# A two-layer graph network and slice attention on one core: fp16 halves for the projections of both layers, rows turned by DMA, and the x W_r rows stored by ACT's queue

### What is the reference?

```python
def _sage_conv(x, src, dst, W_proj, b_proj, W_l, b_l, W_r):
    n = x.shape[0]                                 # 3125 rows of 256; all weights are 256 x 256
    xp = jax.nn.relu(x @ W_proj + b_proj)
    msg_sum = jax.ops.segment_sum(xp[src], dst, num_segments=n)    # 53125 edges, dst sorted
    cnt = jax.ops.segment_sum(jnp.ones_like(dst, dtype=x.dtype), dst, num_segments=n)
    aggr = msg_sum / jnp.maximum(cnt, 1.0)[:, None]
    out = aggr @ W_l + b_l + x @ W_r
    norm = jnp.linalg.norm(out, axis=-1, keepdims=True)
    return out / jnp.maximum(norm, EPS)
# h = relu(_sage_conv(layernorm(x), ..., layer 1)); x = x + _sage_conv(h, ..., layer 2); x = x + attention(layernorm(x))
```

### Which lines change?

x and h rows are split into an fp16 high half (ACT) and an fp16 low half (VectorE in the first front, GpSimd for some of its tiles and for all of layer 2's). One DMA transpose on SyncE's queue turns both halves of a tile. W_proj and W_r are scaled by 64 and split in the same way (layer 2's go through a DRAM scratch); a projection is three fp16 products (high-high, high-low, low-high) for each half of the 256 channels. The factor is undone where the results are read. In the first front ACT's queue stores the x W_r rows. The edge search's steps come earlier in VectorE's order at the start; in layer 2's front there is one buffer for y halves and one for x W_r rows, except for the last tiles, and the last tile's front lies behind the first piece of layer 2's sums. Layer 2's h is kept 64 times larger.

```diff
-        wp = sb("wp", [P, KC, C])
-        wr = sb("wr", [P, KC, C])
+        wp = sb("wp", [P, 2, KC, C], F16)
+        wr = sb("wr", [P, 2, KC, C], F16)
...
-        hT = r.take([P, 2, KC, TN])
+        hT = r.take([P, 2, 2 * KC, P], F16)
+        halves = r.take([P, 2, 2 * C], F16)
...
+    TERMS = (0, 0), (0, 1), (1, 0)
...
# SyncE
-            def store_xr(n, par):
-                sp.wait_ge(xr_ready[0], n + 1)
-                load_rows(xr_dram[bass.ds(n, 1)].rearrange("a p c -> p (a c)"), xr_o[:, par, :], xr_stored[0][par])
+            def turn(k, n, par):
+                sp.wait_ge(lows_ready, T * k + n + 1)
+                if n >= 2:
+                    sp.wait_ge(xr_done[k], n - 1)
+                sp.dma_start_transpose(hT[:, par], halves[:, par]).then_inc(hT_in[par], 16)
...
+            for n in range(2, T):
+                if n + 2 < T:
+                    sp.wait_ge(xn_ready, n + 1)
+                    load_x(n + 2, n % 2)
+                turn(0, n, n % 2)
...
+            for piece, (t0, t1) in enumerate(PIECES):
+                sp.wait_ge(y_half_stored[0], 16 * t1)
+                load_rows(y[0:TN, t0:t1, :], y_all[:, t0:t1, :], y_in2[piece])
+                for n in ((EARLIER + 2, EARLIER + 3), (LAST,), ())[piece]:
+                    turn(1, n, n % 2)
...
# GpSimd
+            def row_lows(k, n, par, src):
+                pool.wait_ge(highs_ready, T * k + n + 1)
+                if k == 0:
+                    pool.wait_ge(lows_ready, n)
+                pool.tensor_tensor(halves[0:TN, par, C:2 * C], src, halves[0:TN, par, 0:C], ALU.subtract).then_inc(lows_ready, 1)
...
# TensorE
-            def turn(k, n, src):
-                pe.wait_ge((xn_ready, h_ready)[k], n + 1)
-                if not isinstance(n, int) or n >= 1:
-                    pe.wait_ge(hT_ready[k], n)
-                for kc in range(KC):
-                    last = pe.transpose(ps[:, 4, kc * TN:(kc + 1) * TN], src[:, kc * P:(kc + 1) * P], ident[0:TN, 0:TN])
-                last.then_inc(x_turned[k], 1)
...
                 for mc in range(KC):
-                    for kc in range(KC):
-                        last = pe.matmul(ps[:, 5, mc * TN:(mc + 1) * TN], wp[:, kc, mc * P:(mc + 1) * P], hT[:, par, kc, :],
-                                         start=(kc == 0), stop=(kc == 1))
+                    steps = [(a, b, kc) for kc in range(KC) for a, b in TERMS]
+                    for a, b, kc in steps:
+                        last = pe.matmul(ps[:, 5, mc * TN:(mc + 1) * TN], wp[:, b, kc, mc * P:(mc + 1) * P], hT[:, par, a * KC + kc, 0:TN],
+                                         start=(a, b, kc) == steps[0], stop=(a, b, kc) == steps[-1])
...
-                for kc in range(KC):
-                    last = pe.matmul(ps[0:TN, 7, 0:C], hT[:, par, kc, :], wr[:, kc, :], start=(kc == 0), stop=(kc == 1))
+                for a, b, kc in steps:
+                    last = pe.matmul(ps[0:TN, 7, 0:C], hT[:, par, a * KC + kc, 0:TN], wr[:, b, kc, :],
+                                     start=(a, b, kc) == steps[0], stop=(a, b, kc) == steps[-1])
...
# ACT
+            def rows_high(k, n, par, half_n, src):
+                act.wait_ge((xn_ready, h_ready)[k], n + 1)
+                if k or not isinstance(n, int) or n >= 2:
+                    act.wait_ge(hT_in[par], turns(k, half_n, par))
+                act.activation(halves[0:TN, par, 0:C], src, ACT.Copy).then_inc(highs_ready, 1)
...
+            def store_xr(n, par):
+                act.wait_ge(xr_ready[0], n + 1)
+                to = xr_dram[bass.ds(n, 1)].rearrange("a p c -> p (a c)")
+                for first, end in ((0, SPLIT), (SPLIT, TN)):
+                    act.dma_start(to[first:end], xr_o[first:end, par, :]).then_inc(xr_stored[0][par], 16)
...
# VectorE, front(n)
                 if not isinstance(n, int) or n + 2 < T:
                     row_moments(n + 2, par)
+                if not isinstance(n, int) or n + 1 < T:
+                    row_lows(n + 1, 1 - par)
...
# VectorE, start
-            front(0, 0, 2)
-            dve.wait_ge(weights_in, 16 * 5)
-            front(1, 1, 2)
-            dve.wait_ge(consts, 4)
+            row_lows(0, 0)
+            weight_lows(0, [(w[:, 0], w[:, 1]) for w in (wp, wr)])
+            dve.wait_ge(consts, 5)
 
             dve.wait_ge(row_in, 16)
...
+            front(0, 0, 2)
+            dve.wait_ge(weights_in, 16 * 3)
+            front(1, 1, 2)
```

More of the change, by code:

```diff
@@ L91, in bass_gnn_ffn_kernel @@
     LEAD = 12
-    TURN_AT, PROJECT_AT, WL_AT = 14, 18, 23
-    LAST_AT = [8, 12, 16, 21]
+    HALVES_AT, PROJECT_AT, WL_AT = 14, 9, 17
+    UNIT = 64.0
+    UNDO = 1 / UNIT, 1 / UNIT ** 2
+    TERMS = (0, 0), (0, 1), (1, 0)
+    LOWS_BY_POOL = [n for n in range(T) if n >= 11 and n not in (20, 21)]
     EARLY = T - 6
@@ L249, in bass_gnn_ffn_kernel @@
         bxs_parts = r.take([1, 3, HG], BF16)
+        w_raw = r.take([P, 4, KC, C])
+        w2_half = r.take([P, 2, 2, KC, C], F16)
         r = over_work()
@@ L456, in _ @@
             load_x(1, 1)
-            load_layer(Wp1, Wr1, Wl1, bp1, bl1, weights_in)
+            load_weights(w_raw[:, 0], Wp1, w_raw_in[0])
+            load_weights(w_raw[:, 1], Wr1, w_raw_in[0])
+            load_weights(wl[:, :, :], Wl1, weights_in)
+            load_biases(bp1, bl1, weights_in)
+            sp.wait_ge(xn_ready, 1)
+            load_x(2, 0)
+            sp.wait_ge(consts, 1)
+            turn(0, 0, 0)
             sp.dma_start(temp, temperature.rearrange("a h b c -> a (h b c)")).then_inc(fold_in, 16)
@@ L462, in _ @@
             sp.dma_start(bsl, b_slice.rearrange("(a g) -> a g", a=1)).then_inc(fold_in, 16)
-            sp.wait_ge(xn_ready, 1)
-            load_x(2, 0)
             sp.wait_ge(xn_ready, 2)
             load_x(3, 1)
[L467 to L481, removed]
+            turn(0, 1, 1)
+            load_weights(w_raw[:, 2], Wp2, w_raw_in[1])
+            load_weights(w_raw[:, 3], Wr2, w_raw_in[1])
+            for n in range(2, T):
[3 more added lines that the diff above has]
+                turn(0, n, n % 2)
             def load_xr(k, n, j, first, chunk=0):
@@ L501, in _, with next_tiles @@
             sp.wait_ge(xpT_ready[0], T)
-            load_layer(Wp2, Wr2, Wl2, bp2, bl2, w2_in)
-            with sp.Fori(1, CH) as ch:
+            sp.wait_ge(w2_stored, 16)
+            for m, w in enumerate((wp, wr)):
+                sp.dma_start(w[:, :, :, :], w2_dram[m]).then_inc(w2_in, 16)
+            load_weights(wl[:, :, :], Wl2, w2_in)
+            load_biases(bp2, bl2, w2_in)
+            def next_tiles(ch):
                 for j in range(CT):
+                    turn(1, CT * (ch - 1) + j, j % 2)
                     load_xr(0, CT * ch + j, j, False)
+            for ch in range(1, CH):
+                next_tiles(ch)
+            turn(1, EARLIER, 0)
             load_xr(0, LAST, 0, False)
+            turn(1, EARLIER + 1, 1)
             sp.wait_ge(agg_done[0], T)
             y_all = y2_dram.rearrange("(t p) c -> p t c", p=TN)
[L511 to L514, removed]
+            for piece, (t0, t1) in enumerate(PIECES):
[3 more added lines that the diff above has]
+                    turn(1, n, n % 2)
             def load_res(n, j, first):
@@ L522, in _ @@
                 load_res(j, j, True)
-            sp.wait_ge(xr_stored[1][1], 16 * (T // 2))
-            for j in range(1, CT):
+            sp.wait_ge(lows_ready, 2 * T)
+            sp.wait_ge(xr_stored[1][0], 16 * (EARLIER + 2))
+            for j in range(CT):
                 load_xr(1, j, j, True)
-            sp.wait_ge(xr_stored[1][0], 16 * (T // 2 + 1))
-            sp.wait_ge(x_turned[1], T)
-            load_xr(1, 0, 0, True)
+            sp.wait_ge(xr_stored[1][1], 16 * 3)
             load_rows(last_o, xr2_dram[LAST], last_in)
@@ L637, in _, with front_lows @@
                 pool.indirect_dma_start(win_s[:, i, :], None, src_1, at).then_inc(win_in, 16)
+            def row_lows(k, n, par, src):
[3 more added lines that the diff above has]
+                pool.tensor_tensor(halves[0:TN, par, C:2 * C], src, halves[0:TN, par, 0:C], ALU.subtract).then_inc(lows_ready, 1)
+            def front_lows(*tiles):
+                for n in tiles:
+                    if n in LOWS_BY_POOL:
+                        row_lows(0, n, n % 2, xn[:, n % 2, :])
             pool.wait_ge(fold_ready, 2)
@@ L743, in store_2, with store_xr, next_tiles @@
+            def store_xr(n):
                 pool.wait_ge(xr_ready[1], n + 1)
-                pool.dma_start(xr2_dram[bass.ds(n, 1)].rearrange("a p c -> p (a c)"), xr_o[:, par, :]).then_inc(xr_stored[1][par], 16)
+                even = isinstance(n, int) and n >= EARLIER and n % 2 == 0
+                pool.dma_start(xr2_dram[bass.ds(n, 1)].rearrange("a p c -> p (a c)"), xr_o[:, int(even), :]
+                               ).then_inc(xr_stored[1][even], 16)
+            def next_tiles(ch):
+                for j in range(CT):
```

(129 more changed lines are left out.)

316 lines of the change are left out of this document (177 added, 139 removed).

### What does the profiler show before the change?

How to read it: one execution, slowest core, us unless ns; L and a number is a source line. 1 busy time by engine, 2 the same in 40 slices (tenths; PEclk the granted TensorE clock), 3 DMA queues, 4 the chain that set the end, 5 groups by cost and what they waited for, 6 DMA issues and landing times. The chain is left out here.

```text
span 631.3 us, 13284 instructions
## 1 busy us (share of the span) xinstructions
PE 597.1 (95%) x3806; PEld 444.9 (70%) x3806; DVE 374.8 (59%) x1038; ACT 285.6 (45%) x636; POOL 144.6 (23%) x202
## 2 busy tenths in 40 slices
PE   3988979899999999999999999999999999799898
PEld 2966868667777777777777766666666666577798
DVE  2848957777676676665742214323557889696432
ACT  2324646677676666666653201010135465663200
POOL 3184020000011010110111201101313466786000
PEclk9979998999999999999999999999999999799999
DMA  6333361300111111111111762123434345367165
GB/s 152 83 79 93 87 74 43 107 2 27 32 51 32 44 41 32 49 41 32 50 26 49 187 174 79 42 74 97 123 87 113 70 104 114 82 159 125 43 193 165
DMA packets 69767, 51.41 MB, mean 81 GB/s; under 512 B 35851, under 2 KB 66434, under 8 KB 69654
## 3 DMA queue, kind: packets, MB, share of 16 engines
q1 hardware_dynamic: 60699, 36.29, 23.3%
q0 software_dynamic: 5168, 11.31, 7.4%
q10 hardware_dynamic: 3850, 3.20, 1.6%
HBM read 27.63 MB, written 16.54 MB: 70 GB/s over the span
## 5 line engine op out<-in xcount | busy, mean ns | idle before, releaser
L950 PE MATMUL ps<-y,adj 125*125 125x512 f16 x1250 | 303.3, 379 | 1.7 <-ACT adj L1281 1.7
L950 PEld LDWEIGHTS ps<-y,adj 125*125 125x125 f16 (+1 forms) x1250 | 159.8, 136 | 75.5 <-ACT adj L1281 1.9
L1281 ACT ACTIVATE adj<-ps 128x500 f16<-128x500 f32 (+1 forms) x156 | 117.7, 758 | 58.4 <-PE ps L888 57.5
L1720 DVE SCALAR_TENSOR_TENSOR work<-ps,rcnt,work 125x256 f32<-125x256 f32 x100 | 48.2, 482 | 76.4 <-PE ps L950 42.8
L1551 DVE TENSOR_TENSOR work<-work,low_t 128x512 f16<-128x512 f16 x157 | 66.0, 421 | 23.9 <-PE ps L888 21.9
L888 PEld LDWEIGHTS ps<-work 128*128 128x128 f16 x628 | 49.4, 98 | 29.7 <-DVE work L1552 0.7
L741 POOL DMA_DIRECT2D y_scratch<-work x24 | 12.9, 537 | 247.9 <-DVE work L1519 247.9
L1552 DVE TENSOR_TENSOR work<-work,key_t 128x500 f16<-128x500 f16 x157 | 64.7, 412 | 0.0
L888 PE MATMUL ps<-work 128*128 128x125 f16 x628 | 62.3, 221 | 0.1
L1311 ACT ACTIVATE ps<-work 125x256 f32<-125x256 f32 x50 | 20.3, 405 | 92.4 <-DVE work L1720 92.4
L868 PE MATMUL ps<-wl,work 128*125 128x256 f32 x200 | 56.1, 405 | 5.4 <-DVE y L1519 4.9
(11 more groups left out here) (208 smaller groups left out, 686.0 us busy)
## 6 DMA issues: line engine op xcount, KB each, us to landing
work<-in_x SPq DMA_DIRECT2D x50, 112.0 KB
work<-xr_scratch SPq DMA_DIRECT2D x50, 112.0 KB
adj<-x_scratch SPq DMA_DIRECT2D x50, 112.0 KB
xr_scratch<-work POOLq DMA_DIRECT2D x25, 125.0 KB, 2.3
x_scratch<-work POOLq DMA_DIRECT2D x25, 125.0 KB, 2.2
y_scratch<-work POOLq DMA_DIRECT2D x24, 125.0 KB, 2.2
xr_scratch<-work SPq DMA_DIRECT2D x25, 112.0 KB
out<-adj ACTq DMA_DIRECT2D x25, 112.0 KB
```

The lines of the kernel that those rows point to most:

```text
L950: last = pe.matmul(ps[0:TN, j % AGG_BANKS[k], :], adj[0:TN, t, bass.ds(TN * n, TN)], y[0:TN, t, :], start=(t == 0), stop=(t == LAST))
L1281: act.activation(adj[:, :, bass.ds(g * SUB * D5, SUB * D5)].rearrange("p s (q d) -> p q s d", q=SUB), ps[:, BANK[q % GC], 0:SUB * KEYS].re ...
L1720: last = dve.scalar_tensor_tensor(out=o, in0=ps[0:TN, j % AGG_BANKS[k], half * C:(half + 1) * C], scalar=rcnt[0:TN, bass.ds(n, 1)], in1=o, ...
```

### What were the times without the change?

| | |
|---|---|
| median of 3 runs | 632.22 us (632.18 to 633.0) |
| the profiled execution's own time | 633.19 us |
| its span | 631.3 us |
| busy: PE / PEld / DVE | 597.1 (95%) / 444.9 (70%) / 374.8 us (59%) |
| busy: ACT / POOL | 285.6 (45%) / 144.6 us (23%) |
| DMA | 51.41 MB, mean 81 GB/s |

### Did it help?

Change in run time: +1.1%.

The changed kernel takes 639.58 us (median of four executions, 636.04 to 641.33) against 632.2 us: a ratio of 1.0107, 95% interval 1.0063 to 1.0151, so 7 us slower. The profiled execution is the fastest of the four (636.04 us, span 634.5 us); it accounts for 3.2 us of the loss, and what the slower three add is not in this trace.

What follows compares the result with a forecast made beforehand. TensorE was taken to bound the kernel where the change acts. Layer 2's front saves about 16 us, layer 1's end returns about 4 (net -12), the first front gives -3: sum -15 us, so 617 us, range 603 to 630.

Steps and rivals of the forecast that it cites:

- layer 2's part: Layer 2's front among layer 1's sums, and layer 1's end: about 16 us saved, about 4 us back, net -12 us.
- The first step that failed: First front, before layer 1's sums: 0.4 us gained over some 20 tiles, less 5 us for the start: -3 us.
- The start's term: Start of the first front: waiting for split weights and the edge search was to cost 5 us.
- Layer 2's front saves 0.67 us a tile: Among layer 1's sums: a tile falls from 2.07 to 1.40 us; 25 tiles save about 16 us.
- The second step that failed: End of layer 1: last three tiles' turns queue behind 1 MB pieces of y; TensorE waits about 4 us.
- The other side: Turns 5 us or more, first front 4.8 us a tile, layer 1's end waits 10 us: 638 us; slower 0.10.

### Why was the prediction wrong?

The forecast was 617 us, 15 us faster; the time was 639.58 us, 7.4 us slower than 632.2.

**Main cause.** The change takes work off TensorE, and in the first front TensorE's work was not what set the pace. With the first front put back and only layer 2's front changed, the kernel took 633.76 us, 0.14% over the kernel before by the ratio of means (interval 0.9977 to 1.0050), against 1.07% with both (1.0063 to 1.0151), so about 6 of the 7.4 us are the first front's. And in the kernel before, with 0.67 us of TensorE work left out of each of the first front's 25 tiles (17 us, as much as the change saves) and nothing else touched, layer 1's sums began 2.3 us earlier and the time fell by 0.6%, 3.4 us. The first front by TensorE's time, up to the start of layer 1's sums, in one execution of each:

| first front, us | length | TensorE busy | TensorE idle | VectorE busy | granted clock |
|---|---|---|---|---|---|
| kernel before | 115.4 | 94.6 | 20.8 | 77.1 | 0.94 |
| changed | 123.1 | 83.5 | 39.6 | 84.2 | 0.93 |
| before, with work left out | 113.1 | 83.9 | 29.2 | 78.3 | 0.91 |

The change takes 11.1 us off TensorE's busy time there and adds 18.8 us of idle time (39.6 for 20.8). With work only left out, 10.7 us come off and 8.4 us of idle time are added. The profile before held a sign of this in one stretch, and no proof:

```profile
60.00:75.00 15.00, 13.72 (x89) 11.97 (x88) 14.61 (x71) 8.44 (x27) 0.00 (x0) 1.00 0.27 73
75.00:90.00 15.00, 14.03 (x92) 11.89 (x91) 11.75 (x45) 8.79 (x28) 4.37 (x2) 1.00 0.53 74
```

The first time behind the comma is TensorE's, the third VectorE's. From 60 to 75 us VectorE is at 14.61 of 15 us, fuller than TensorE at 13.72. In the next slice (14.03 and 11.75), and in all other slices of 15 us of the first front, TensorE is the fuller. The edge search shares VectorE with the rows' normalising, the y low halves and the biases, and a row passes several engines before TensorE can use it.

**Where the forecast's 15 us went.** Of the 22.6 us between forecast and time, about 13 lie in layer 2's part, which was to gain 12 us and with the first front put back gained nothing that can be told from none, and about 9 in the first front, which was to gain 3 us and lost 6.

**The first step that failed: the first front gains a little ("0.4 us over some 20 tiles, less 5 us for the start").** From the folding to the turned keys, the kernel before took 39.4 us and the changed one 37.9; from there to the sums 49.8 and 52.3. Together nothing was gained over some 90 us where 8 were forecast, and the start lost 6.7 us (the folding at 32.9 for 26.2 us). The start's term was nearly right in size and the gain was not there. Where the start was mended, with VectorE's old order, the folding came 3.1 us earlier and the keys 0.5. The new path of a row is also longer, as the changed kernel's first tile shows (all engines in order of time):

```profile
7.82 0.41 DVE L1616 TENSOR_SCALAR work<-work 125x256 f32<-125x256 f32 x1
...
9.60 0.40 ACT L1313 ACTIVATE work<-work 125x256 f16<-125x256 f32 x1
...
10.03 0.43 DVE L1643 TENSOR_TENSOR work<-work 125x256 f16<-125x256 f32 x1 [0.67 <-ACT work L1313]
...
10.54 1.32 SPq L462 DMA_TRANSPOSE work<-work  x1
...
15.23 1.42 PE L926 MATMUL ps<-work,wp 128*128 128x125 f16 x12 [6.83 <-DMA work<-work]
```

From the normalising to the first projection it is 7.4 us, 4.7 of them in the turn; in the kernel before it was 4.4 us (6.91 to 11.29). Why the front became slower, and not only no faster, is not settled to a single piece. With the relu put ahead of the next high half on ACT the wait moved to VectorE and the kernel took 640.9 us; with the stores of the x W_r rows back on SyncE's queue it took 639.76; without the rows' low halves 636.12, an interval that overlaps the changed kernel's; with VectorE's old order at the start 638.18. Turning on TensorE instead took 645.21 us, but brought an in-order wait of its own, so the price of the DMA turn alone stays open.

**Layer 2's front saves 0.67 us a tile, as forecast, but by luck, and a part is lost.** The forecast took the old projections and turn at 2.07 us and the new ones at 1.40. The old ones took 1.99 on the mean (the W_proj steps 0.91 and not 0.99) and the new ones 1.32, so two errors of 0.08 cancel. Layer 1's sums with what lies between them shrank by 18.0 us. But 7.9 us of that is only moved: three projections (1.77 each), two W_l products (0.87) and four turns (0.22) of the last tiles used to stand among the sums. Twenty tiles at 0.67 us should have given 13.4 us beside that, and 10.1 are seen; TensorE is idle 2.6 us there for 0.8 before (1.6 us are waits for turns by DMA), the rest is not itemised.

**The second step that failed, and the larger one: the end of layer 1 costs 8 to 11 us, not 4.** The gap between the two layers' sums grew from 8.0 to 17.2 us, 9.2 us, and what follows took 4.2 us more, 3.6 of them the last tile's front (365.63 to 368.14) and a 1.08 us wait of layer 2's sums for ACT. Of these 13.4 us, 5.7 are the moved work at its new price (three projections, two W_l products), so 7.7 are cost. With the first front put back it was 11.7 and 5.4 us more, so 11.4 of cost, and that is all that layer 2's front had saved. The prediction put its 4 us down to turns queued behind 1 MB loads. With two of these turns moved ahead of the loads (first front as before) the gap shrank only from 19.7 to 18.0 us, the whole to 632.11 us. There a relu that TensorE needed (its matmuls had started at 339.65) stood on ACT behind the squares of tile 24, and these behind rows of x W_r whose load was issued at 338.45 and for which VectorE waited 3.31 us. With that relu moved ahead too, the gap was 15.8 us and the whole 631.3 us, neither of the two to be told from the kernel before (0.9964 to 1.0010 and 0.9958 to 1.0012). What stays is four tiles' fronts that nothing overlaps: at 2.19 us each (1.32 and 0.87) 8.8 us.

**TensorE's clock takes a second bite at each wait.** In the changed kernel's gap the granted clock is 0.80, and behind the 2.92 us wait for a relu twelve W_proj steps took 1.21 us to the next start, not 0.66. The Trainium skill (TensorE: Matmul & The Clock Gate, "What's actually happening") tells of two states, 1.2 and 2.4 GHz, the lower after idling; the trace agrees, as the matmuls behind the wait run at about half the rate. None of the terms of the forecast had this price in it.

**The other side.** The sentence on how it could end slower gave turns of 5 us or more, 4.8 us a tile and 638 us. The time is near, the reason is right only in part: the gap at the end of layer 1 did grow by 9.2 us where it had 10, but the median turn landed in 3.1 us.

### What carries over to other kernels?

Before taking work off the fullest engine, cut the span into its stages and ask in each how long that engine waits, and for whom: 95% over the span hid a first front of 115.4 us in which TensorE was idle for 20.8. Busy shares alone do not settle it, since in most slices of that front TensorE was still the fullest engine. The cheapest test is to leave the work out of the old kernel at that stage, with every wait kept; what that saves is an upper mark for what a faster form of the work can save there, and here it was 3.4 of 17 us. And when work is moved from among long matmul runs to behind them, price it in full, with waits and the lower clock behind each wait. Here that came to 8 to 11 us, as much as the cheaper work had saved.

### What did the runs show of the hardware?

- A DMA turn of 128 x 512 fp16 within the on-chip memory landed in 2.4 to 8.3 us (median 3.1); the first one, issued beside the weights' loads, took 4.7 us to the projection's start.
- Twelve fp16 matmuls of 125 columns take the same 0.66 us as six of 256 columns.
- Three fp16 products in place of one fp32 product took about three quarters of its time: 0.66 us for 0.89 (W_proj) and 0.66 for 0.86 (W_r), among long runs of matmuls.
- GpSimd's fp16 low half of 125 x 256 took 0.67 us in the median (0.66 to 2.87, 37 of them), where VectorE took 0.39 to 0.43 us (13 of them).
- With TensorE work left out of the old kernel's first front, the granted clock from 60 to 75 us was 0.82 and not 1.00, at 12.94 us busy for 13.72 (one execution each).
